# A sandwich layer of attention and routing on one core: the last units and the closing steps in another order

**Profile.** The page is one execution under the profiler, slowest core; times in us unless marked ns, Lnnn a source line. Parts: engine busy times, 40 slices in busy tenths (PEclk is TensorE's granted clock), DMA queues, the critical chain, the costliest instruction groups (busy, mean ns, idle before and its releaser), DMA issues.

```text
span 282.2 us, 7172 instructions
## 1 busy us (share of the span) xinstructions
PE 265.4 (94%) x2503; PEld 233.0 (83%) x2503; DVE 205.6 (73%) x687; ACT 164.5 (58%) x497; POOL 194.6 (69%) x365
## 2 busy tenths in 40 slices
PE   7987999999999999999999999999999999998762
PEld 7666988898989899899989898989889998996650
DVE  3889999998755667587757666767667766767674
ACT  3776877785756556556546665555656555666130
POOL 4199999964256865589766976698558977775262
PEclk9999999999999999999999999999999999999985
DMA  7996400000021222212322222222321232222001
GB/s 219 396 383 215 143 11 2 0 2 0 3 53 33 58 57 58 56 32 59 74 58 56 59 50 65 49 58 58 76 51 36 59 74 58 58 54 49 2 20 37
DMA packets 42563, 20.35 MB, mean 72 GB/s; under 512 B 38240, under 2 KB 40480, under 8 KB 42528
## 3 DMA queue, kind: packets, MB, share of 16 engines
q1 hardware_dynamic: 42528, 19.90, 27.4%
HBM read 9.60 MB, written 1.05 MB: 38 GB/s over the span
## 4 chain that ended last, share of the span: by engine, by line
PE 60%; POOL 17%; DVE 8%; DMA 5%; issue 4%; ACT 3%; SPq 0%; POOLq 0%; DVEq 0%; ACTq 0%
PE qk_ps L890 19%; PE v_ps L908 10%; PE o_ps L944 9%; PE z_ps L926 6%; PE s_ps L866 5%; DMA pT<-probs 3%; POOL expos L397 3%; PE z_ps L930 3%; PE s_ps L863 3%; POOL expos L395 2%; POOL w_lo L387 2%; DMA w_raw<-in_weights_dram 2%; POOL probs L406 2%; POOL w_hi L381 2%; PE pT_ps L944 2%
## 5 line engine op out<-in xcount | busy, mean ns | idle before, releaser
L495 ACT ACTIVATE qk_hi<-qk_ps 128x512 f16<-128x512 f32 x63 | 37.3, 593 | 50.7 <-PE qk_ps L890 50.7
L890 PE MATMUL qk_ps<-xT_hi,w_hi 128*128 128x256 f16 x252 | 61.9, 273 | 0.2
L890 PE MATMUL qk_ps<-xT_lo,w_hi 128*128 128x256 f16 x252 | 61.8, 273 | 0.0
L395 POOL TENSOR_SCALAR expos<-expos,inv_sum 128x128 f32<-128x128 f32 x63 | 24.1, 383 | 47.2 <-DVE inv_sum L732 46.2
L717 DVE SCALAR_TENSOR_TENSOR qk_lo<-qk_ps,qk_hi 128x512 f16<-128x512 f32 x63 | 43.5, 690 | 15.1 <-ACT qk_hi L495 13.7
L724 DVE SCALAR_TENSOR_TENSOR z_lo<-z_ps,z_hi 128x256 f16<-128x256 f32 x64 | 27.1, 424 | 35.5 <-ACT z_hi L508 35.4
L890 PE MATMUL qk_ps<-xT_hi,w_lo 128*128 128x256 f16 x252 | 48.1, 273 | 0.0
L406 POOL TENSOR_TENSOR probs<-expos,probs 128x384 f16<-128x384 f32 x47 | 43.0, 915 | 4.0
L508 ACT ACTIVATE z_hi<-z_ps 128x256 f16<-128x256 f32 x64 | 24.5, 384 | 30.0 <-PE z_ps L930 29.7
L944 PE MATMUL o_ps<-w_hi,z_hi 128*128 128x256 f16 x112 | 30.6, 273 | 2.6 <-DVE z_lo L724 2.6
L908 PE MATMUL v_ps<-w_hi,xT_hi 128*128 128x256 f16 x128 | 31.4, 273 | 0.4 <-DVE w_lo L568 0.4
(11 more groups left out here) (166 smaller groups left out, 725.7 us busy)
## 6 DMA issues: line engine op xcount, KB each, us to landing
w_raw<-in_weights_dram SPq DMA_DIRECT2D x16, 512.0 KB, 7.1
out_dram<-out_sb SPq DMA_DIRECT2D x8, 128.0 KB, 2.0
x_sb<-in_x_dram SPq DMA_DIRECT2D x3, 256.0 KB, 8.4
pT<-probs SPq DMA_TRANSPOSE x47, 2.8
x_sb<-in_x_dram SPq DMA_DIRECT2D x2, 128.0 KB, 2.1
rw_sb<-in_router_w_dram SPq DMA_DIRECT2D x1, 64.0 KB, 8.5
eb_sb<-in_expert_b_dram SPq DMA_DIRECT2D x1, 64.0 KB, 9.2
rb_sb<-in_router_b_dram SPq DMA_DIRECT2D x1, 32.0 KB, 8.3
```

What stands on the lines that cost most here:

```text
L395: nc.gpsimd.tensor_scalar(expos[:, s, 0:P], expos[:, s, 0:P], inv_sum[:, s, 0:1], P_SCALE, ALU.mult, ALU.mult)
L495: nc.scalar.activation(qk_hi[:, U % 2, :], qk_bank(U)[:, :], ACT.Copy, scale=QKV_DOWN).then_inc(qk_hi_done, 1)
L890: last = nc.tensor.matmul(qk_bank(U)[:, part * SEQ:(part + 1) * SEQ], w[i][:, h, base + c * P:base + (c + 1) * P], xT[j][:, c, b * SEQ:(b ...
```

**Timings so far.**

- Median of 3 runs: 281.64 us (281.02 to 282.39)
- Profiled execution, its own time: 284.02 us
- Span of its profile: 282.2 us
- TensorE busy in the span: 265.4 us (94%)
- VectorE / ScalarE / GpSimd busy: 205.6 / 164.5 / 194.6 us
- Chain that ended last, share by engine: TensorE 60%, GpSimd 17%, VectorE 8%, DMA 5%, issue 4%, ScalarE 3%

**Reference program.**

```python
def attn(x):                                   # x: 4 x 256 x 256
    q, k, v = (einsum('bsd,hed->bhse', x, W) for W in (W_Q, W_K, W_V))
    scores = einsum('bhse,bhme->bhsm', q, k) / sqrt(128)
    pattern = softmax(where(causal, -1e9, scores))
    z = einsum('bhsm,bhme->bhse', pattern, v)
    return einsum('bhse,hde->bsd', z, W_O)
def ffn(h):
    scores = softmax(h @ router_weight.T + router_bias)
    topk_w, topk_idx = top_k(scores, 8)
    return h * sum(topk_w) + einsum('tk,tkh->th', topk_w, expert_bias[topk_idx])
x = x + layernorm(attn(layernorm(x)))
x = x + layernorm(ffn(layernorm(x)))
```

**Change tried.**

- The two halves of the last pair's values (units 62 and 63) are projected in step 62 of TensorE's loop, behind the last scores and around the output product of unit 60, and not in steps 60 and 61. ScalarE and VectorE split them later accordingly.
- The transposes of unit 63 go into `s_ps` and not into `qk_ps`, and the sums of unit 62 into `v_ps[0]` and not into `z_ps`; waits for the shared banks go. The value product of unit 63 stands ahead of the output product of unit 62.
- On VectorE, the mixing of tile 5 stands behind the low parts of the last transposes. On GpSimd, the normalising of tile 5 stands behind the inverse deviations of tiles 6 and 7.
- Idle transposes, which only keep TensorE at work: 18 and not 24 behind the last output product, and 8 new ones between the routing products and the transposes of what was chosen.

```diff
--- before.py
+++ after.py
@@ -171,7 +171,13 @@
 
         def pT_bank(U):
 
+            if U == UNITS - 1:
+                return s_ps
             return pT_ps if U < CROSSBAR[0] else qk_ps
+
+        def z_bank(U):
+
+            return v_ps[0] if U == UNITS - 2 else z_ps
 
         x_loaded = [sem(f"x_loaded{b}") for b in range(B)]
         x1_loaded = sem("x1_loaded")
@@ -423,9 +429,9 @@
             finish(5, "mix rstd")
             finish(6, "attn rstd")
             finish(7, "attn rstd")
-            finish(5, "norm mix")
             finish(6, "mid rstd")
             finish(7, "mid rstd")
+            finish(5, "norm mix")
             finish(5, "output")
             finish(6, "mix eps")
             finish(7, "mix eps")
@@ -505,7 +511,7 @@
             def sums_high(U):
                 if U >= 0:
                     act.wait_ge(z_summed, U + 1)
-                    nc.scalar.activation(z_hi[:, U % 2, :], z_ps[:, 0:SEQ], ACT.Copy,
+                    nc.scalar.activation(z_hi[:, U % 2, :], z_bank(U)[:, 0:SEQ], ACT.Copy,
                                          scale=Z_DOWN).then_inc(z_hi_done, 1)
 
             def copy_attention(b):
@@ -542,19 +548,25 @@
                 if U % 2:
                     values_high((U + 1) // 2)
                 vo_high(U + 5)
-            for U in range(LATER, UNITS):
+            for U in range(LATER, UNITS - 1):
                 sums_high(U - 2)
                 if U > HEADS and U % HEADS == 2:
                     copy_attention(U // HEADS - 1)
                 for e, step in finish_steps(STEPS, U):
                     finish(e, step)
-                if U > LATER and U % 2 == 0:
+                if LATER < U < UNITS - 2 and U % 2 == 0:
                     values_high(U // 2)
                 queries_keys_high(U + 2)
                 exponentials(U + 1)
+                if U == UNITS - 2:
+                    values_high(U // 2)
                 pT_high(U)
                 for e, step in finish_steps(STEPS_AT_END, U):
                     finish(e, step)
+            sums_high(UNITS - 3)
+            for e, step in finish_steps(STEPS, UNITS - 1) + finish_steps(STEPS_AT_END, UNITS - 1):
+                finish(e, step)
+            pT_high(UNITS - 1)
             sums_high(UNITS - 2)
             sums_high(UNITS - 1)
             for step in ("copy mid", "exponentials", "copy chosen"):
@@ -721,7 +733,7 @@
             def sums_low(U):
                 if U >= 0:
                     dve.wait_ge(z_hi_done, U + 1)
-                    nc.vector.scalar_tensor_tensor(out=z_lo[:, U % 2, :], in0=z_ps[:, 0:SEQ], scalar=Z_DOWN,
+                    nc.vector.scalar_tensor_tensor(out=z_lo[:, U % 2, :], in0=z_bank(U)[:, 0:SEQ], scalar=Z_DOWN,
                                                    in1=z_hi[:, U % 2, :], op0=ALU.mult,
                                                    op1=ALU.subtract).then_inc(z_split, 1)
 
@@ -778,10 +790,9 @@
                     token_moments(X_TILE_AT[U])
                 if U == HEADS - 1:
                     centre_router()
-            for U in range(LATER, UNITS):
+            for U in range(LATER, UNITS - 1):
                 if U > LATER:
                     invert_sums(U)
-                pT_low(U - 1)
                 sums_low(U - 2)
                 negate_scores(U + 1)
                 if U == LATER:
@@ -793,7 +804,12 @@
                 queries_keys_low(U + 2)
                 for e, step in finish_steps(STEPS_AT_END, U):
                     finish(e, step)
+            invert_sums(UNITS - 1)
+            pT_low(UNITS - 2)
+            values_low(UNITS // 2 - 1)
+            sums_low(UNITS - 3)
             pT_low(UNITS - 1)
+            finish(5, "mix")
             sums_low(UNITS - 2)
             finish(5, "mix stats")
             finish(5, "mix moments")
@@ -873,8 +889,11 @@
                         pe.wait_ge(probs_scaled, U + 1)
                     else:
                         pe.wait_ge(last_probs_scaled, 1)
-                    if U > 0:
+                    if 0 < U < CROSSBAR[0]:
                         pe.wait_ge(pT_split, tensor_count(U) - 1)
+                    if U == UNITS - 1:
+
+                        pe.wait_ge(neg_max_ready, UNITS)
                     for n in range(BLOCKS):
                         last = nc.tensor.transpose(pT_bank(U)[:, n * P:(n + 1) * P],
                                                    expos[:, U % 2, n * P:(n + 1) * P], ident[:, :])
@@ -921,13 +940,14 @@
                         pe.wait_ge(pT_split, tensor_count(U))
                     pe.wait_ge(v_split, U // 2 + 1)
                     if U > 0:
-                        pe.wait_ge(z_split, U)
+
+                        pe.wait_ge(z_split, min(U, UNITS - 2))
                     for n, (i, j) in enumerate(SPLIT):
-                        nc.tensor.matmul(z_ps[:, 0:SEQ], v[i][:, g, 0, hh, :],
+                        nc.tensor.matmul(z_bank(U)[:, 0:SEQ], v[i][:, g, 0, hh, :],
                                          pT[:, s, j * PCOLS:j * PCOLS + SEQ],
                                          start=(n == 0), stop=False, skip_group_check=True)
                     for n, (i, j) in enumerate(SPLIT):
-                        last = nc.tensor.matmul(z_ps[:, P:SEQ], v[i][:, g, 1, hh, :],
+                        last = nc.tensor.matmul(z_bank(U)[:, P:SEQ], v[i][:, g, 1, hh, :],
                                                 pT[:, s, j * PCOLS + SEQ:(j + 1) * PCOLS],
                                                 start=False, stop=(n == 2), skip_group_check=True)
                     last.then_inc(z_summed, 1)
@@ -980,10 +1000,16 @@
                 if U < LATER:
                     turn_probs(U)
                 project_qk(U + 2)
+                if U == UNITS - 2:
+
+                    project_v(UNITS // 2 - 1, 0)
                 add_head(U - 2)
+                if U < UNITS - 4:
+                    project_v(U // 2 + 1, U % 2)
+                if U == UNITS - 2:
+                    project_v(UNITS // 2 - 1, 1)
                 if U >= LATER:
                     turn_probs(U)
-                project_v(U // 2 + 1, U % 2)
                 if U - 2 in X_TILE_AT:
                     tokens_turn(X_TILE_AT[U - 2])
                 if U == HEADS - 1:
@@ -994,15 +1020,18 @@
             turn_probs(UNITS - 1)
             add_head(UNITS - 3)
             values(UNITS - 2)
+            values(UNITS - 1)
             add_head(UNITS - 2)
-            values(UNITS - 1)
             add_head(UNITS - 1)
 
-            keep_busy(24)
+            keep_busy(18)
             for e in (6, 7):
                 finish(e, "turn mid")
                 keep_busy(4)
-            for step in ("route", "turn chosen", "mix"):
+            for e in (6, 7):
+                finish(e, "route")
+            keep_busy(8)
+            for step in ("turn chosen", "mix"):
                 for e in (6, 7):
                     finish(e, step)
 
```

**Predicted.** TensorE's in-order work and idle stretches were taken to bound the last units, GpSimd's chain and TensorE's clock the closing steps: 281.64 - 1.0 - 0.7 - 0.7 = 279.2 us, range 277.9 to 280.8.

**Outcome.** The kernel now needs 0.51% less time.

The changed kernel takes 280.54 us (median of 13 runs) against 282.19 us of the kernel before in the same series, 1.65 us less by the medians. The ratio over all runs is 0.9949, with a 95% interval from 0.9934 to 0.9964: 0.51%, about 1.4 us, faster.

A forecast was written before the change was run, and what follows sets the result against it.

The forecast's parts named there:

- the first term: Last units: late projection of the last values and two own banks cut TensorE's idle 2.9 us to 1.9, gaining 1.0 us.
- The 0.6 us wait of the last transposes: Last units: TensorE's idle stretch waiting for pT, which the two own banks were to remove.
- the forecast 1.9 us: Last units: what was to remain of TensorE's 2.9 us of idle time after the change.
- the late split as a price: ScalarE and VectorE split the last values just ahead of the last transposes' copies; if fully serial, it costs 1.3 us.
- The second term: Closing steps on GpSimd: var_mid no longer stands behind y_n of another tile, saving 0.7 us.
- The third term: Closing mix: eight transposes in TensorE's wait for chosen probably keep 2.4 GHz; 0.7 us taken of 2.96 us busy.
- six idle transposes fewer cost nothing: Ahead of the wait for chosen: dropping six idle transposes should cost nothing.

**Why the prediction was right in direction and too large.**

The main cause of the measured gain (280.54 us against 282.19 us, 1.65 us by the medians; 1.71 us in the two traces from unit 62 on) is three shorter stretches of 0.5 to 0.6 us each: the last units' attention, the inverse deviations on GpSimd, and the mix products at full clock. All three were named in the prediction; it gave them 1.0, 0.7 and 0.7 us.

The step that failed is the first term, in its mechanism as well as its size. It said that moving the projection of the last values behind the last scores fills idle time of TensorE, and that this, with the two own banks, shortens its idle time from 2.9 to 1.9 us and so gains 1.0 us. The move lost time. The last scores did not start earlier: 6.84 us after the first matmul of unit 62's queries and keys in both kernels. Besides TensorE's projections, VectorE's queue stood before them: the low part of unit 63's queries and keys waited behind tile 5's choice of experts, an instruction that lasted 0.70 us before and 0.82 us after, and 0.22 us for tile 6. From the kernel before, VectorE's choice and low part and TensorE's last scores:

```profile
255.47 0.70 DVE L631 SCALAR_TENSOR_TENSOR chosen<-struck,expo 128x64 f32<-128x64 f32 x1
256.34 0.68 DVE L717 SCALAR_TENSOR_TENSOR qk_lo<-qk_ps,qk_hi 128x512 f16<-128x512 f32 x1
257.08 0.23 PE L863 MATMUL s_ps<-qk_hi 128*128 128x128 f16 x1
```

The low part ends 0.06 us ahead of the scores, so time freed on TensorE alone could not bring them forward. With the choice put behind the low part, and its transpose behind the scores, the late projection did bring the scores forward, to 6.28 us. Behind the scores the move costs time. ScalarE's split of the values stands ahead of its copy of unit 62's transposes, so that VectorE's low part of these starts 0.32 us later; then VectorE's own split, 0.68 us, stands ahead of the low part of unit 61's sums, which starts 0.82 us later in all. With the projection and its splits alone put back, the kernel was 0.74 us shorter than the changed one.

What gained in that term is the rest of it. With the new order and the own banks, the last value product runs ahead of the second last output product, and the stretch between the two last output products shrinks from 2.26 to 0.86 us. The late projection takes 0.81 us of this back (unit 63's output product starts at 14.37 us with the projection put back, and at 15.18 in the changed kernel), so 0.59 us are left of the 1.0 forecast. The 0.6 us wait of the last transposes, which the prediction counted as gain, hid behind the low part of unit 61's sums: with the bank of their own and the projection put back, the stretch from the last scores to unit 61's output product was 4.41 us, and 4.42 before. The listed waits of TensorE did come to the forecast 1.9 us, but by luck: 0.8 us of them are new, for tile 5's choice and the low part of the queries and keys, and two further stands of about 0.2 us are not listed. The prediction named the late split as a price, but did not follow it through the queues of ScalarE and VectorE.

The second term, 0.7 us for inverse deviations that no longer stand behind another tile's normalising on GpSimd, came out at 0.57 us between the residual sum and the logits of tile 7: a remaining 0.16 us between the moments and the variance had been counted as gain. Putting the old order back cost only 0.40 us, since the new one lets an addition on GpSimd run against VectorE's choice of experts for tile 7 (0.37 us against 0.23).

The third term, 0.7 us because the clock stays at 2.4 GHz through the mix products, was right in mechanism: without the eight added idle transposes the granted clock averaged 0.57 over the mix, and the kernel was 0.60 us longer. The Trainium skill, "TensorE: Matmul & The Clock Gate", section "Part 1: The HAM clock gate", says that idleness lowers the clock to 1.2 GHz and activity restores it; the trace agrees, with 2.08 us for the four mix products in the run without the eight, and 1.13 in the changed kernel at a granted clock of 1.00. TensorE was 0.94 us faster from the choice of tile 7 to the end of its mix (2.76 us before, 1.82 after), but only 0.52 us reached the sum behind it, because VectorE still had tile 6's statistics ahead of it. In the changed kernel's VectorE timeline:

```profile
273.16 0.48 DVE L653 SCALAR_TENSOR_TENSOR y_sb<-h_sb,top_sum,s_ps 128x256 f32<-128x256 f32 x1
273.68 0.43 DVE L265 BATCH_NORM_STATS2 bn_mix<-y_sb 128x6 f32<-128x256 f32 x1
274.02 0.46 DVE L653 SCALAR_TENSOR_TENSOR y_sb<-h_sb,top_sum,v_ps 128x256 f32<-128x256 f32 x1
```

TensorE's last product ended at 273.56 us; VectorE took it up at 274.02. This is read from the trace; another order there was not tried.

That six idle transposes fewer cost nothing is borne out: TensorE was free 0.15 us before the residual of tile 6 came, and the clock stayed at 1.00.

**What to carry to other kernels.**

An engine's listed waits can fall by 1.0 us and the stretch by 0.59: compare the start times of the same work, and not only the sum of the waits. Before work is moved out of the way on the engine that looks full, follow what the freed step waits for on the other engines: a second queue can stand just as far along, and then the move gains nothing and pays where the work lands. In a tail where several engines work in order, read each engine's queue for the one instruction that stands in front of the critical one, and price the move by what is second in line. Idle transposes in a wait can hold the clock, and their worth is what the engine behind TensorE can use.

**What the runs showed of the hardware.**

A short VectorE instruction with two operands in SBUF, started after a TENSOR_TENSOR of GpSimd's, lasted until that was done. From the changed kernel's timelines of both engines:

```profile
254.08 0.92 POOL L412 TENSOR_TENSOR probs<-expos,probs 128x384 f16<-128x384 f32 x1
254.25 0.82 DVE L643 SCALAR_TENSOR_TENSOR chosen<-struck,expo 128x64 f32<-128x64 f32 x1
254.95 0.73 POOL L376 TENSOR_TENSOR out_sb<-y_n,x_mid 128x256 f32<-128x256 f32 x1
255.11 0.22 DVE L648 TENSOR_REDUCE top_sum<-chosen 128x1 f32<-128x64 f32 x1
255.25 0.68 DVE L729 SCALAR_TENSOR_TENSOR qk_lo<-qk_ps,qk_hi 128x512 f16<-128x512 f32 x1
```

`chosen` ends 0.07 us after GpSimd's subtraction, which starts 0.17 us ahead of it. The reduction and the low part behind it, with one SBUF operand each, keep their usual 0.22 and 0.68 us beside GpSimd's next addition. Of tile 7, `chosen` lasted 0.37 us and ended 0.08 us after GpSimd's addition; with that addition earlier it lasted 0.23 us. Of tile 6, it started 0.10 us ahead of that addition and kept its 0.22 us. The Trainium skill, "SBUF — State Buffer", section "Who interferes with whom", states that a VectorE instruction with two SBUF inputs contends with a GpSimd instruction that reads SBUF, and one with a single SBUF input, outside VectorE's two-port modes, does not; these rows agree on both. Two rows of the run with tile 5's statistics moved fit less well: `chosen` of tile 7, started 0.07 us after GpSimd's normalising (TENSOR_SCALAR, 128x256), lasted only 0.25 us, and `h_sb` of tile 7, with one 128x256 tensor read from SBUF, lasted 0.77 us beside GpSimd's addition and 0.40 in the changed kernel. The cause of both is open.

The granted clock fell after a wait of 1.50 us in the run without the eight idle transposes, and after 2.1 us before; with the eight and the old order on GpSimd it held.
